# Order of tasks in an attention stage: exponentials, output projection, and the transposes of maxima

## The diff under test

In the plan, the output projection of tile 1 (`WO`, 1) goes from behind the embeddings' transposes to ahead of the values of tile 2. ScalarE runs both exponentials of a unit back to back where the second half begins with a `K` projection (one unit of five); where it begins with `RT`, that copy stays between them. VectorE runs the tasks of a half in plan order, ahead of latents, indices and embeddings, where it ran only `VAL` ahead of these. The maxima are transposed all at once, into 16 or 32 partitions of 128, where 2 or 4 transposes put them on 8 partitions; their copies by DMA become 4 for a tile and 8 for the latents, where there were 2.

```diff
@@ -231,8 +231,8 @@
         bdV = [sba(f"bdV{j}", [P, LH // 2, 2, OW]) for j in range(2)]
         probT = [sba(f"probT{j}", [P, G, 512]) for j in range(2)]
         latT = sba("latT", [P, G, 512])
-        low = [sba(f"low{j}", [2 * G, KC, P]) for j in range(2)]
-        lowl = sba("lowl", [2 * G, TS, P])
+        low = [sba(f"low{j}", [H, P]) for j in range(2)]
+        lowl = sba("lowl", [LH * TS, P])
         rem = sba("rem", [P, LH, HD])
         loc = sba("loc", [P, H, HD])
         remT = sba("remT", [P, P])
@@ -330,7 +330,7 @@
 
 
         plan = [
-            [("MT", 1), ("ET", 0), ("ET", 1), ("VAL", 2), ("ET", 2), ("ET", 3), ("WO", 1), ("MX", 0)],
+            [("MT", 1), ("ET", 0), ("ET", 1), ("WO", 1), ("VAL", 2), ("ET", 2), ("ET", 3), ("MX", 0)],
             [("RT", 2), ("Q", 0), ("RO", 2)],
             [("MT", 2), ("VAL", 3), ("WO", 2), ("MX", 1)],
             [("RT", 3), ("Q", 1), ("RO", 3)],
@@ -459,11 +459,13 @@
                             sp.wait_ge(s_mA, m.out(task))
                             for j in range(2):
                                 if s == 0:
-                                    sp.dma_start(Gq[q % 2][HD * (1 - j)::32, j, :].rearrange("p (t k) -> p t k", t=TS),
-                                                 lowl[j::2, :, :]).then_inc(s_low[s], 16)
+                                    for t in range(TS):
+                                        sp.dma_start(Gq[q % 2][HD * (1 - j)::32, j, t * P:(t + 1) * P],
+                                                     lowl[j * TS + t::2 * TS, :]).then_inc(s_low[s], 16)
                                 else:
-                                    sp.dma_start(Qt[q % 2][HD * (1 - j)::32, j, :, (s - 1) * P:s * P],
-                                                 low[(s - 1) % 2][j::2, :, :]).then_inc(s_low[s], 16)
+                                    for c in range(KC):
+                                        sp.dma_start(Qt[q % 2][HD * (1 - j)::32, j, c, (s - 1) * P:s * P],
+                                                     low[(s - 1) % 2][2 * j + c::2 * KC, :]).then_inc(s_low[s], 16)
                     for task in half:
                         name, t = task
                         if name == "WO" and m.here(task):
@@ -647,12 +649,8 @@
                                      ACT.Copy).then_inc(s_mA, 1)
             elif name == "MX":
 
-                if t == 0:
-                    nc.scalar.activation(lowl[:, :, :], bank[0:2 * G, :].rearrange("p (t k) -> p t k", t=TS),
-                                         ACT.Copy, scale=-1.0).then_inc(s_mA, 1)
-                else:
-                    nc.scalar.activation(low[(t - 1) % 2][:, :, :], bank[0:2 * G, 0:KC * P].rearrange("p (c k) -> p c k", c=KC),
-                                         ACT.Copy, scale=-1.0).then_inc(s_mA, 1)
+                dst = lowl if t == 0 else low[(t - 1) % 2]
+                nc.scalar.activation(dst[:, :], bank[0:LH * TS if t == 0 else H, 0:P], ACT.Copy, scale=-1.0).then_inc(s_mA, 1)
             elif name == "Q":
 
                 for j in range(2):
@@ -741,14 +739,15 @@
                 for s in range(NU):
                     for task in plan[2 * s]:
                         act_misc(act, m, task, b, nx)
-                    first, rest = plan[2 * s + 1][0], plan[2 * s + 1][1:]
                     run = m.old if s == 0 else m.new
+                    tasks = plan[2 * s + 1]
                     if run:
                         act_exp(act, NU * b + s - 1, (s - 1) % NU, 0)
-                    act_misc(act, m, first, b, nx)
+                    if tasks[0][0] == "RT":
+                        act_misc(act, m, tasks[0], b, nx)
                     if run:
                         act_exp(act, NU * b + s - 1, (s - 1) % NU, 1)
-                    for task in rest:
+                    for task in tasks[tasks[0][0] == "RT":]:
                         act_misc(act, m, task, b, nx)
 
             sequence(0, 0)
@@ -778,12 +777,8 @@
             elif name == "MX":
 
                 pe.wait_ge(s_max, 2 * (NU * b + t + 1))
-                if t == 0:
-                    tops = mxl[:, :].rearrange("p (g j t) -> p t (g j)", g=G, t=TS)
-                else:
-                    tops = mx[:, t % 2, :].rearrange("p (g j c) -> p c (g j)", g=G, c=KC)
-                for n in range(TS if t == 0 else KC):
-                    mm = nc.tensor.transpose(bank[0:2 * G, n * P:(n + 1) * P], tops[:, n, :], c_ident)
+                tops = mxl[:, :] if t == 0 else mx[:, t % 2, :]
+                mm = nc.tensor.transpose(bank[0:LH * TS if t == 0 else H, 0:P], tops, c_ident)
             elif name == "RT":
                 pe.wait_ge(s_rem, TS * bt + t + 1)
                 mm = nc.tensor.transpose(bank[:, 0:P], rem[:, :, :].rearrange("p h d -> p (h d)"), c_ident)
@@ -1015,7 +1010,7 @@
 
 
                 pe.wait_ge(s_max, drained)
-                pe.wait_ge(s_low[u], 32 * b + 32)
+                pe.wait_ge(s_low[u], (16 * 2 * (TS if u == 0 else KC)) * (b + 1))
                 t = u - 1
                 for r in range(2):
                     for g in range(G):
@@ -1423,7 +1418,9 @@
                         dve_tops(dve, NU * b + n // 2, n // 2)
                     for task in half:
                         name, t = task
-                        if name == "VAL" and (m.old if lag(task) else m.new):
+                        if name != "VAL":
+                            dve_misc(dve, m, task, b, q, base)
+                        elif m.old if lag(task) else m.new:
                             dve_outputs(dve, b - lag(task), (q + lag(task)) % 2, t, base)
                     if m.make and n == POOL_AT:
                         dve_latents(dve, m, base)
@@ -1431,8 +1428,6 @@
                         dve_indices(dve, b + 3)
                     if ahead and n in EMBED_AT:
                         dve_embed(dve, b + 2, EMBED_AT[n], (q + 2) % HB, base)
-                    for task in half:
-                        dve_misc(dve, m, task, b, q, base)
 
             for b in range(SEQS + 1):
                 sequence(b, b % HB, 0)
```

## What the kernel has to compute

```python
h = _L0_tok_ref(x, 102, tok_table, pos_table, seg_table)      # rows gathered, scaled
h = h + attn(_layernorm(h))
h = h + ffn(_layernorm(h))

def attn(x):
    Q, K, V = heads(x @ wq), heads(x @ wk), heads(x @ wv)      # 16 heads of 16
    sc = jnp.where(mask, jnp.einsum('bhnid,bhnjd->bhnij', Qb, Kw) / np.sqrt(16), -jnp.inf)
    local = jnp.einsum('bhnij,bhnjd->bhnid', jax.nn.softmax(sc, axis=-1), Vw)
    lsc = jnp.where(lmask, jnp.einsum('bhsd,bhnd->bhsn', GQ, GK) / np.sqrt(16), -jnp.inf)
    rem = jnp.einsum('bhsn,bhnd->bhsd', jax.nn.softmax(lsc, axis=-1), GV) @ r_out_w
    out = sigmoid(Q . gate_local_w) * local + sigmoid(Q . gate_remote_w) * rem
    return out @ w_out
```

## Baseline

| What | Value |
|---|---|
| time, median of 3 runs | 2989.23 us (2988.74 to 2992.73) |
| profiled execution | 2997.63 us, span 2995.8 us |
| TensorE busy, whole span | 2690.4 us (90%) |
| VectorE, ScalarE, GpSimd busy | 1740.3, 1264.1, 974.0 us |
| TensorE busy from 200 to 800 us (attention) | 567.61 us of 600 |
| VectorE, ScalarE busy in the same stretch | 362.08, 288.82 us |
| TensorE busy from 2100 to 2980 us (experts) | 855.88 us of 880 |
| granted clock in these two stretches | 0.99, 1.00 |
| one issue of a copy of maxima into the queries, median | 541 ns |

### Its profile

The page is one execution under the profiler, slowest core; times in us unless marked ns, Lnnn a source line. Parts: engine busy times, 40 slices in busy tenths (PEclk is TensorE's granted clock), DMA queues, the critical chain, the costliest instruction groups (busy, mean ns, idle before and its releaser), DMA issues. The chain is left out here.

```text
span 2995.8 us, 109215 instructions
## 1 busy us (share of the span) xinstructions
PE 2690.4 (90%) x47880; PEld 1879.4 (63%) x47880; DVE 1740.3 (58%) x5573; ACT 1264.1 (42%) x2659; POOL 974.0 (33%) x1417
## 2 busy tenths in 40 slices
PE   2799999999999999999999998439999999999998
PEld 1566766666666666766666676316566665666665
DVE  3455666565565555665555655677666675675710
ACT  1444444444444544444444444014334443344342
POOL 2323323323323323323322321014443443434433
PEclk9999999999999999999999999669999999999999
DMA  2000000000000000000000000101211212111120
GB/s 64 19 22 24 24 22 25 24 20 25 24 20 25 24 20 24 23 22 24 24 20 23 24 22 15 38 15 33 70 45 51 65 34 68 47 54 61 34 67 29
DMA packets 56353, 98.29 MB, mean 33 GB/s; under 512 B 10332, under 2 KB 41000, under 8 KB 55880
## 3 DMA queue, kind: packets, MB, share of 16 engines
q0 software_dynamic: 18624, 51.14, 6.0%
q1 hardware_dynamic: 37256, 40.17, 4.0%
HBM read 55.88 MB, written 33.82 MB: 30 GB/s over the span
## 5 line engine op out<-in xcount | busy, mean ns | idle before, releaser
L900 PE MATMUL banks<-hT,w 128*128 128x512 f32 x1024 | 469.7, 607 | 11.2 <-ACT hT L714 10.8
L1165 DVE TENSOR_REDUCE mx<-banks 128x8 f32<-128x1024 f32 x256 | 301.6, 1220 | 215.5 <-PE banks L1008 215.4
L530 POOL TENSOR_TENSOR h<-ve,mhalf 128x2 f32<-128x2 f32 x128 | 95.0, 742 | 818.0 <-DVE ve L1206 818.0
L688 ACT ACTIVATE probT<-banks 128x1024 f32<-128x1024 f32 x256 | 262.6, 1026 | 232.1 <-PE banks L1051 232.1
L725 ACT ACTIVATE hid<-banks,b 128x512 f32<-128x512 f32 x256 | 175.8, 687 | 401.8 <-PE banks L900 401.8
L900 PEld LDWEIGHTS banks<-hT,w 128*128 128x128 f32 x1024 | 188.4, 192 | 214.0 <-issue 198.1
L508 POOL DMA_INDIRECT rows<-in_tok_table,idx_now x132 | 138.5, 1049 | 459.1 <-DVE hres L1143 367.7
L1064 PE MATMUL V_ps<-Ve,probT 128*64 128x17 f32 x4096 | 273.0, 213 | 5.6 <-issue 5.5
L1064 PE MATMUL V_ps<-Vo,probT 128*64 128x17 f32 x4096 | 273.7, 214 | 3.7 <-issue 3.4
L1064 PEld LDWEIGHTS V_ps<-Ve,probT 128*64 128x64 f32 x4096 | 258.6, 141 | 26.7 <-issue 26.7
L1064 PEld LDWEIGHTS V_ps<-Vo,probT 128*64 128x64 f32 x4096 | 258.9, 142 | 6.6 <-issue 6.5
(11 more groups left out here) (223 smaller groups left out, 5734.7 us busy)
## 6 DMA issues: line engine op xcount, KB each, us to landing
h_rows<-h SPq DMA_DIRECT2D x128, 130.0 KB, 1.9
w<-in_w SPq DMA_DIRECT2D x16, 1024.0 KB, 5.1
Qt<-low SPq DMA_DIRECT2D x256, 4.0 KB
rows<-in_tok_table,idx_now POOLq DMA_INDIRECT x132, 3.5
out_rows<-orow,idx_cur POOLq DMA_INDIRECT x128, 2.5
Gq<-lowl SPq DMA_DIRECT2D x64, 8.0 KB
b<-in_b SPq DMA_DIRECT2D x8, 128.0 KB, 4.6
hrow<-h_rows,idx_next POOLq DMA_INDIRECT x64, 2.8
```

The source lines that it names most:

```text
L530: nc.gpsimd.tensor_tensor(out=own[:, D:D + 2], in0=ve1[:, t % 2, :], in1=mhalf[:, :].to_broadcast([P, 2]), op=ALU.pow).then_inc(s_rs1, 1)
L688: nc.scalar.activation(dst[:, 2 * pair:2 * pair + 2, :], banks[:, 2 * pair:2 * pair + 2, :], ACT.Exp).then_inc(s_exp, 1)
L900: mm = nc.tensor.matmul(S_ps[m % 2][:, 0:GT * P], w1[:, c, m * P:(m + 1) * P], hT[g % 2][:, c, :], start=c == 0, stop=c == KC - 1)
L1165: nc.vector.tensor_reduce(tops.rearrange("p (g h) -> p g h", g=2), banks[:, 2 * pair:2 * pair + 2, :].rearrange("p g (h k) -> p g h k", h= ...
```

## A guess before measuring

The prediction took TensorE to bound the attention stage. Terms of 44.7, 21.5 and 25 us made 91 us together, or 2,898 us; with 4 us given back it forecast 2,902 us, between 2,878 and 2,930 us.

## On the chip

New time over old: 0.9728, so faster.

The changed kernel took 2911.9 us (median of 4 runs, 2903.31 to 2924.72) against 2988.98 us before (4 runs), a ratio of 0.9728 with a 95% interval of 0.9699 to 0.9758. Its profiled execution, the longest of the four, had a span of 2922.7 us, 73.1 us less than the profiled execution before.

A forecast was written before the change was run, and what follows sets the result against it.

The forecast's parts named there:

- First step: Attention stage: TensorE's wait for the exponential ahead of the next masks, once in each of 32 sequences, goes; all 44.7 us counted.
- Second step: Attention stage: TensorE's waits for VectorE's read of the output projection, ahead of V and Q matmuls, go; 21.5 us.
- Third step: Output projection moved ahead of the values of tile 2: put at zero, its transposed input's wait being only 0.6 us.
- Fourth step: Transposes of maxima on TensorE: 5 in a sequence instead of 12, 224 fewer in all; 25 us counted, at most 35.
- Fifth step: Waits hidden behind the removed ones may show, for a transposed output's copy or V's bank; 4 us given back.
- The feared slower way: More copies of maxima land late, holding key scores 3 us per sequence: 96 us lost, 2,995 us; chance of slower 0.03.

## Afterwards

### Why the prediction came out right in the total, and which steps missed

The prediction was 2,902 us, within 2,878 and 2,930, and the kernel took 2911.9 us. TensorE bounds the attention stage, and the change took waiting and work off it. The main cause is the order of ScalarE's two exponentials: with that order alone put back, the changed kernel took 2966.43 us instead of 2918.47 us.

Two measures are used below. One is the median time. The other is the mean length of those of the 32 sequences in which the granted clock was 1.00, because dips of the clock come and go from run to run: in eight runs the changed kernel took 2900.62 to 2926.86 us, the shortest ones at the highest mean clock.

- **First step, the exponential behind the Kt copies, put at 44.7 us: right, and the main cause.** In one unit of five, ScalarE ran 1.45 us of Kt copies between the two exponentials, and TensorE, which needs all four score banks for the next masks, waited for the second one once in each sequence. With only this order put back, the changed kernel was 48 us slower and the wait stood at 42.2 us again. With only this order changed, the kernel before took 2950.62 us instead of 3000.69 us, 50 us less. That is about two thirds of the gain, and it needs no other part.
- **Second step, VectorE's reads of the output projection ahead of embeddings and latents, put at 21.5 us: right in mechanism, somewhat small.** With VectorE's old order and the old place of the output projection, the kernel took 2951.23 us instead of 2918.47 us, and 24.5 us of the waits were back. That is 33 us by the medians, 26 us by the ratios to the kernel before, and 32 us by the sequences at a clock of 1.00. VectorE's order was never put back alone, so the two parts are separated only by the next step.
- **Third step, the output projection ahead of the values, put at zero because of its small wait for an input: not confirmed.** With it alone put back, no wait for its read came back, and the sequences at a clock of 1.00 were 52.67 us against 52.52 us long. But the ratio to the kernel before was 0.9786 instead of 0.9751 and 0.9728 in two sets of runs, that is 10 to 17 us, with overlapping intervals. The granted clock was lower, 0.956 to 0.962 against 0.963 to 0.969, and another kernel on the same chip had 0.964 to 0.968. TensorE's pauses at the values, for nothing that the profile shows, were 12.1 us against 6.4 and 3.0 us, and over eight traces they were 7.7 to 12.2 us with the old place and 1.8 to 6.4 us with the new one. The prediction looked at waits for engines only. That the old place goes with more of these pauses is seen; why, and whether they bring the clock down, isn't shown.
- **Fourth step, seven transposes of maxima fewer in a sequence, put at 25 us: price right, result near it while the clock holds.** Two transposes with the hand-over to the masks took 0.31 us and one takes 0.20 us, so one costs 0.11 us. With the old transposes and copies put back, the sequences at a clock of 1.00 grew by 0.70 us, 22 us in all, and TensorE's busy time in them by as much. The median grew by 10 us, with overlapping intervals.
- **Fifth step, 4 us given back to waits that come to light: about the right size for those waits, but not what held the gain down.** The wait for the gates' copy went from 5.1 to 6.5 us, for the transposed mix from 0.6 to 2.3 us, and for the transposed output of the attention over the latents from 5.8 to 5.4 us. In the sequences at a clock of 1.00 the change gave 3.0 us each (55.56 to 52.58 us), or 95 us in 32, a little over the 91 us of the sum. The median gave 77 us. In the trace of the changed kernel at 2922.7 us, the 29 inner sequences gained 84 us, and the ends of the stage lost 12.5 us at granted clocks of 0.89 to 0.90, where the kernel before had 0.97 and 1.00. In its second trace, at 2898.6 us, the inner sequences gained 106 us, as fewer of them lay below 1.00 (4 instead of 9), and the last spacing was again 58.79 us at 0.90 against 53.67 us at 1.00. So the distance between 91 and 77 us goes with the clock and with pauses that change from run to run, and the prediction had no term for either. What makes them more frequent isn't shown. That the total came within 10 us of the forecast owes something to luck: 87 us were forecast, the parts were worth 95 us at a clock of 1.00, and a loss of 18 us that was left out took back more than the difference.
- **The feared slower way, copies of maxima landing late: it didn't happen.** There are 768 copies by DMA where there were 320, and the trace has no wait of TensorE for any of them. (The 96 us feared, on top of 2,898 us, make 2,994 us and not 2,995 us.)

### What to carry to other kernels

Where two halves of a bank set are released by one engine, run both releasing instructions back to back, and put other copies of that engine behind them: here 1.45 us of copies between them cost TensorE 1.4 us in each of 32 sequences, though ScalarE was busy only 42% of the time. (In the other four units a short copy still stands between the exponentials; what that costs was not tried.) In an engine's queue, put what frees a shared PSUM bank ahead of what only works for a later stage. And where the runs of a kernel spread by 26 us with the clock, compare the repeated stretches at a granted clock of 1.00 and the waits, and read a 10 us difference of medians only with them. But count the dips as well: a comparison at 1.00 leaves out what an order of work costs by bringing the clock down.

### What the runs showed of the hardware that had not been expected

A dip of the clock costs microseconds in a sequence of some 52 us, and here it came behind a pause of about 1 us. In the kernel with only the output projection's place put back, windows of 1 us, TensorE busy (instructions), granted clock, share of DMA, GB/s:

```profile
1187.00:1188.00 1.00, 0.41 (x15) 1.00 0.02 4
...
1192.00:1193.00 1.00, 1.00 (x24) 1.00 0.00 0
1193.00:1194.00 1.00, 0.17 (x4) 1.00 0.00 0
1194.00:1195.00 1.00, 0.84 (x25) 0.85 0.00 0
1195.00:1196.00 1.00, 1.00 (x23) 0.50 0.09 16
...
1200.00:1201.00 1.00, 1.00 (x24) 0.50 0.01 2
1201.00:1202.00 1.00, 1.00 (x18) 0.74 0.02 4
```

and the instruction that ended the second pause:

```profile
1194.16 0.18 PE L1059 MATMUL V_ps<-Vo,probT 128*64 128x17 f32 x1 [0.99 <-issue]
```

TensorE paused 0.99 us, at "issue", for nothing that the profile shows, in the middle of the values; the pause before, in the windows from 1186 to 1188 us, was 0.80 us. Then the granted clock was 0.50, the lower of its two levels (1.2 GHz), for over 6 us in which TensorE was busy throughout, and came back to 1.00. The Trainium skill (TensorE: Matmul & The Clock Gate, Part 1, table of the two states) gives 1.2 GHz for an idle TensorE and 2.4 GHz for a busy one. The trace agrees on the two levels, 0.50 and 1.00 (the windows in between hold some of each), but here TensorE stood at the lower one while it was busy throughout.

That sequence had a second such dip at its end and took 63.1 us, of which TensorE was busy for 58.79 us; the shortest took 51.26 us with 50.81 us busy. So TensorE was busy for 8.0 of the 11.8 us more, with the same work at a lower clock, and idle for the rest. In the changed kernel a sequence at a mean of 0.94 took 57.86 us (54.62 us busy) against 51.42 us (51.01 us busy) at 1.00, with the same 1365 instructions: 3.6 of the 6.4 us more are busy time.
